# Last attention of a four-layer network: PSUM banks dealt out anew between scores and maxima

### What is the reference?

```python
def _ln_t(v, eps=1e-05):
    m = jnp.mean(v, axis=-1, keepdims=True)
    s = jnp.var(v, axis=-1, keepdims=True)
    return (v - m) / jnp.sqrt(s + eps)
...
    def _L3_attn_ref(x, wq, bq, wk, bk, wv, bv, wo, bo):
        NUM_HEADS = 8
        B, T, D = x.shape
        H = NUM_HEADS
        hd = D // H
        scale = hd ** (-0.5)
        ...
        q = split_heads(x @ wq.T + bq)
        k = split_heads(x @ wk.T + bk)
        v = split_heads(x @ wv.T + bv)
        scores = jnp.einsum('bhqd,bhkd->bhqk', q, k) * scale
        mask = jnp.triu(jnp.ones((T, T), dtype=bool), k=1)
        scores = jnp.where(mask[None, None], jnp.float32(-1000000000.0), scores)
        attn = jax.nn.softmax(scores, axis=-1)
        out = jnp.einsum('bhqk,bhkd->bhqd', attn, v)
        out = out.transpose(0, 2, 1, 3).reshape(B, T, D)
        return out @ wo.T + bo
...
    x = x + _L0_conv_ref(_gn(x), ...)
    x = _L1_conv_ref(x, ...)
    t = _to_tokens(x)
    t = t + _L2_attn_ref(_ln_t(t), ...)
    t = t + _L2_ffn_ref(_ln_t(t))
    t = t + _L3_attn_ref(_ln_t(t), ...)
    t = t + _L3_ffn_ref(_ln_t(t), ...)
```

### What was edited?

The score pairs give up banks 0 to 3 for three single banks, 4 to 6: head number e of the running count uses bank 4 + e % 3. The exp of a pair becomes two instructions, one a head. Each adds one to the count of finished exps, so the counts in the waits double; a pair of scores, which before waited for the exps of the pair two back, now waits for the first exp of the pair just before it. The pieces and the small users take turns on four banks, 0 to 3, and wait for the user four back instead of three back.

```diff
--- before.py
+++ after.py
@@ -1503,7 +1503,7 @@
             return j0 * P, n * P
 
         def first_bank(user):
-            return 4 + slot[user] % 3
+            return slot[user] % 4
 
         def rows_of(v):
             return 3 * GL * GROUPS[units[v][1]][1]
@@ -1552,8 +1552,8 @@
             pe.wait_ge(z.k_rdy, len(picks) // 2)
 
             def take(user):
-                if slot[user] >= 3:
-                    before = users[slot[user] - 3]
+                if slot[user] >= 4:
+                    before = users[slot[user] - 4]
                     pe.wait_ge(frees[before[0]], nth[before])
                 return first_bank(user)
 
@@ -1575,24 +1575,24 @@
                 g, i = units[u]
                 j0, n = GROUPS[i]
                 c0, w = columns(s)
-                e = 2 * s + hp
+                e = 2 * (2 * s + hp)
                 if e >= 2:
                     pe.wait_ge(z.p_rdy, e - 1)
                 diag = mt >= j0
                 for a in range(2):
                     at = PAIR_ROWS * a
-                    ins = nc.tensor.matmul(bank[:, 2 * (e % 2) + a, c0:c0 + w], K[at:at + ROWS + 3, g * NP + hp, mt * P:(mt + 1) * P],
+                    ins = nc.tensor.matmul(bank[:, 4 + (e + a) % 3, c0:c0 + w], K[at:at + ROWS + 3, g * NP + hp, mt * P:(mt + 1) * P],
                                            Q[at:at + ROWS + 3, g * NP + hp, j0 * P + c0:j0 * P + c0 + w], start=True, stop=not diag)
                 if diag:
                     for a in range(2):
-                        ins = nc.tensor.matmul(bank[:, 2 * (e % 2) + a, c0:c0 + P], k.cstb("ident"), k.cstb("maskT"), start=False, stop=True)
+                        ins = nc.tensor.matmul(bank[:, 4 + (e + a) % 3, c0:c0 + P], k.cstb("ident"), k.cstb("maskT"), start=False, stop=True)
                 ins.then_inc(z.st_ps, 1)
 
             def values(s):
                 u, mt = steps[s]
                 g, i = units[u]
                 c0, w = columns(s)
-                pe.wait_ge(z.p_rdy, 2 * (s + 1))
+                pe.wait_ge(z.p_rdy, GL * (s + 1))
                 if mt == 0 and u:
                     pe.wait_ge(z.o_sb, u)
                 for h in range(GL):
@@ -1657,11 +1657,12 @@
                 elif what == "scores":
                     s, hp = x
                     c0, w = columns(s)
-                    e, at = 2 * s + hp, 2 * (2 * s + hp) % RING
-                    act.wait_ge(z.st_ps, e + 1)
+                    e = 2 * (2 * s + hp)
+                    act.wait_ge(z.st_ps, 2 * s + hp + 1)
                     if hp == 0 and GL * s >= RING:
                         act.wait_ge(z.pv, s - RING // GL + 1)
-                    nc.scalar.activation(pr[:, at:at + 2, c0:c0 + w], bank[:, 2 * (e % 2):2 * (e % 2) + 2, c0:c0 + w], ACT.Exp).then_inc(z.p_rdy, 1)
+                    for a in range(2):
+                        nc.scalar.activation(pr[:, (e + a) % RING, c0:c0 + w], bank[:, 4 + (e + a) % 3, c0:c0 + w], ACT.Exp).then_inc(z.p_rdy, 1)
                 elif what == "den":
                     n = span(x)[1]
                     act.wait_ge(z.d_ps, x + 1)
```

### What does the profiler show before the change?

How to read it: one execution, slowest core, us unless ns; L and a number is a source line. 1 busy time by engine, 2 the same in 40 slices (tenths; PEclk the granted TensorE clock), 3 DMA queues, 4 the chain that set the end, 5 groups by cost and what they waited for, 6 DMA issues and landing times. The chain is left out here.

```text
span 10295.1 us, 120965 instructions
## 1 busy us (share of the span) xinstructions
PE 7796.2 (76%) x43454; PEld 3744.6 (36%) x43454; DVE 6842.1 (66%) x12758; ACT 4591.7 (45%) x7390; POOL 2836.7 (28%) x1523
## 2 busy tenths in 40 slices
PE   5777778697777967777786977779677777869674
PEld 2352335323353233523353233532335233532353
DVE  5767586675866768675866758667676758667213
ACT  3533554344543645335543445436353355435321
POOL 4600073101810046000731018100460007310242
PEclk9987899778997989878997889879898789978897
DMA  2010000100001000100001000100001000010025
GB/s 86 1 47 1 13 17 1 47 1 20 10 18 30 1 29 1 47 1 13 17 1 47 1 16 10 28 20 1 23 1 47 1 11 10 1 47 1 26 59 179
DMA packets 144444, 239.50 MB, mean 23 GB/s; under 512 B 38339, under 2 KB 109806, under 8 KB 137296
## 3 DMA queue, kind: packets, MB, share of 16 engines
q1 hardware_dynamic: 108752, 198.01, 6.7%
q0 software_dynamic: 16512, 24.07, 0.8%
q10 hardware_dynamic: 18560, 9.44, 0.3%
HBM read 135.42 MB, written 122.68 MB: 25 GB/s over the span
## 5 line engine op out<-in xcount | busy, mean ns | idle before, releaser
L1712 DVE TENSOR_REDUCE l_attention_mx<-bank 128x1 f32<-128x512 f32 (+3 forms) x2880 | 1765.3, 659 | 654.2 <-PE bank L1566 348.1
L1664 ACT ACTIVATE l_attention_pr<-bank 128x1024 f32<-128x1024 f32 (+3 forms) x1856 | 1414.6, 798 | 1090.8 <-PE bank L1588 614.4
L715 POOL TENSOR_TENSOR l_scan_hc<-l_scan_state,l_scan_cbc 128x960 f32<-128x960 f32 (+1 forms) x640 | 1356.3, 2135 | 140.5 <-DVE l_scan_state L692 133.3
L1566 PE MATMUL bank<-l_attention_K,l_attention_Q 48*128 48x512 f16 (+3 forms) x3200 | 1109.3, 414 | 67.3 <-DVE l_attention_mx L1712 52.0
L623 PE MATMUL bank<-l_scan_hc,cf 128*128 128x480 f32 (+1 forms) x2560 | 1137.6, 564 | 16.5 <-POOL l_scan_hc L715 16.5
L692 DVE TENSOR_TENSOR_SCAN l_scan_state<-bank,l_scan_end,l_scan_u 128x480 f32<-128x480 f32 (+1 forms) x1024 | 1122.2, 1154 | 7.1 <-ACT bank L660 7.1
L1584 PE MATMUL bank<-l_attention_Q,l_attention_K 51*128 51x512 f16 (+3 forms) x3712 | 825.7, 354 | 50.1 <-DMA l_attention_Q<-l_attention_rows 35.7
L1599 PE MATMUL bank<-l_attention_pr,l_attention_V 128*32 128x512 f32 (+3 forms) x7424 | 855.9, 537 | 0.0
L490 POOL MEMSET gpad<- 128x2500 f32 x8 | 17.4, 2181 | 3011.8 <-issue 2965.7
L639 ACT ACTIVATE l_scan_cbc<-bank 128x480 f32<-128x480 f32 (+1 forms) x640 | 354.8, 554 | 816.1 <-POOL l_scan_hc L715 622.6
L953 PEld LDWEIGHTS bank<-l_attention_V,l_attention_pr 128*128 128x128 f32 x5184 | 691.1, 194 | 54.6 <-ACT l_attention_pr L991 3.2
(11 more groups left out here) (349 smaller groups left out, 12775.3 us busy)
## 6 DMA issues: line engine op xcount, KB each, us to landing
dram_parts<-l_attention_hl SPq DMA_DIRECT2D x64, 576.0 KB, 10.5
l_attention_Q<-dram_parts SPq DMA_DIRECT2D x48, 576.0 KB, 7.2
l_attention_K<-dram_parts SPq DMA_DIRECT2D x48, 576.0 KB, 7.8
dram_y<-dram_zero SPq DMA_DIRECT2D x16, 1152.0 KB, 8.2
l_combine_y<-dram_y SPq DMA_DIRECT2D x8, 2304.0 KB, 18.4
dram_buf<-A SPq DMA_DIRECT2D x10, 1188.0 KB, 14.0
l_expert_xe<-dram_buf SPq DMA_DIRECT2D x48, 247.5 KB, 3.1
X<-in_x SPq DMA_DIRECT2D x16, 576.0 KB, 8.4
```

What stands on the lines that cost most here:

```text
L715: nc.gpsimd.tensor_tensor(hc[:, s % LAG, :, 0:w], state[:, s % LONG, :, 0:w], mid(cbc[:, s % RING, 0:w], NH2), ALU.mult).then_inc(z.hc_rdy, 1)
L1566: ins = nc.tensor.matmul(bank[:, b, a * n * P:(a + 1) * n * P], Q[at:at + ROWS, r, j * P:(j + 1) * P], K[at:at + ROWS, r, m0 * P:(m0 + n) ...
L1664: nc.scalar.activation(pr[:, at:at + 2, c0:c0 + w], bank[:, 2 * (e % 2):2 * (e % 2) + 2, c0:c0 + w], ACT.Exp).then_inc(z.p_rdy, 1)
L1712: nc.vector.tensor_reduce(mx[:, units[u][0], h0:h0 + 2 * nh - 1:2, j, m0 // GN], bank[:, first_bank((what, x)), 0:nh * n * P].rearrange("p ...
```

### What were the times without the change?

| What | Before |
|---|---|
| time, median of three | 10292.16 us |
| profiled execution: its time, its span | 10296.93 us, 10295.1 us |
| TensorE, VectorE, ScalarE busy over the span | 76%, 66%, 45% |
| maxima of the pieces, L1712 | 2880 instructions, 1765.3 us busy |
| exps of the scores, L1664 | 1856 instructions, 1414.6 us busy, 1090.8 us idle before them |
| weight loads of the pieces, L1566 | 1003.7 us idle before them, 722.7 us of it put down to the maxima of L1712 |

### What did the forecast say?

TensorE was taken to set the pace: 41 us an image lost to score waits, less 10 won by the fourth bank, net 31, 250 us over eight images, giving 10530 us, range 10370 to 10690.

### What happened to the run time?

The kernel now needs 3.5% more time.

The change made the kernel slower: 10665.69 us, median of four runs (10627.59 to 10684.71), against 10296.86 us for the kernel before on the same chip; ratio 1.0352, 95% interval 1.0319 to 1.0386. That is 369 us, 46 us for each of the eight images.

What follows compares the result with a forecast made beforehand.

Steps and rivals of the forecast that it cites:

- TensorE sets the pace, and most of its waits for the maxima are not real ones: In the changed stage, TensorE matmuls busy 327.56 of 357.00 us in the last image; the loading side mostly idles behind value matmuls.
- a bound of 29 us an image on the fourth bank: Fourth bank for the pieces: wins back at most the 29 us an image TensorE really stands still; 10 us counted.
- The second pair of a step has to wait for the first exp of the first pair, and TensorE stalls in between: Score pairs in a full-width step: about 1.29 us from pair to pair, TensorE stalling near 0.45 us.
- Some 6 us on narrower steps: Stalls between score pairs in steps narrower than full width: some 6 us an image.
- The sum: Loss of 41 us an image from score waits less 10 from the fourth bank: net 31, 250 us over eight.
- The doubled exps fall mostly into ScalarE's idle time: Two exps a pair on ScalarE: 168 ns more a full pair, near 39 us an image, mostly hidden in its idle time.
- The full-width term: TensorE stalls near 0.45 us between the pairs of each of 56 full-width steps: 25 us an image.
- The 10 us for the end of the stage: End of the stage, where pieces run out: about 10 us more lost an image.
- The way to the other side: VectorE's lateness delays TensorE; wider ring recovers 15 us an image, pieces fill new waits: about 10170 us; faster side 0.11.

### Why was the prediction right in its direction and short in its size?

The main cause of the slowdown from 10297 to 10666 us is that, with three single score banks, a pair of scores can start only when the first exp of the pair just before it has ended. With the old banks, the split exps and this one wait added, the kernel took 10790.28 us; with the split exps and without the wait, 10327.81 us. The wait costs 462 us, the split 29 us, and the fourth bank for the maxima wins back 139 us (10804.63 us without it). The wait costs twice: TensorE stands still in each step, and in the stretches that follow its granted clock falls to half. With the gaps filled by matmuls whose result nobody reads, the kernel without the fourth bank took 10621.07 us instead of 10804.63. Below, "blocks" are the stage's ten query blocks in the order in which they run; the fifth and sixth have 256 queries and 18 steps each, the others 512 queries.

- **TensorE sets the pace, and most of its waits for the maxima are not real ones: right.** Before the change 722.7 us of idle time of the weight loads are put down to the maxima, but the matmuls of the pieces themselves idled for 52.0 us on that account:

```profile
L1566 PE MATMUL bank<-l_attention_K,l_attention_Q 48*128 48x512 f16 (+3 forms) x3200 | 1109.3, 414 | 67.3 <-DVE l_attention_mx L1712 52.0
```

  The prediction put a bound of 29 us an image on the fourth bank and counted 10 us. It won 139 / 8 = 17 us by the medians; in the third image 8.9 us (first four blocks 166.70 to 157.80 us, granted clock 0.81 to 0.83). The difference goes with the granted clock of the first four blocks in the other images, for which the prediction had no term.
- **The second pair of a step has to wait for the first exp of the first pair, and TensorE stalls in between: right, in place and mechanism.** For a full-width step 1.29 us from pair to pair and a stall near 0.45 us were forecast. In the eighth block of the third image after the change, at full clock:

```profile
3680.53 0.60 PE L1584 MATMUL bank<-l_attention_Q,l_attention_K 51*128 51x512 f16 x2
...
3681.82 0.39 PE L1584 MATMUL bank<-l_attention_Q,l_attention_K 51*128 51x512 f16 x2 [0.69 <-ACT l_attention_pr L1665]
```

  The second pair starts 1.29 us after the first, as forecast, and TensorE stood still for 0.69 us of it in this step. The block as a whole, with the split alone and then after the change:

```profile
3564.20:3597.10 32.90, 31.08 (x226) 10.77 (x224) 16.16 (x32) 23.47 (x51) 0.00 (x0) 1.00 0.01 2
```

```profile
3681.20:3718.00 36.80, 31.91 (x224) 10.94 (x224) 16.03 (x32) 24.59 (x52) 0.00 (x0) 1.00 0.01 1
```

  (The columns are start:end, length, busy time of TensorE, its weight loads, VectorE, ScalarE and GpSimd, the granted clock, DMA share and GB/s.) It took 36.80 us in place of 32.90, both at full clock: 0.33 us more for each of its 12 steps, 9 of them full-width.
- **"Some 6 us on narrower steps": this is the step that failed.** The two blocks of 256 queries, 36 steps in the third image, went from 58.60 to 96.60 us, 38 us more. A narrow step has a shorter exp (0.380 us against 0.594), but in most of these steps no pieces fill its gap: in the timeline of such a step after the change both pieces come with the first pair, and TensorE then stands still for 0.47 us until the exp has ended. So a narrow step loses about as much as a wide one even at full clock. The fifth block with the split alone, and then after the change in the seventh image, where the clock stayed up for the whole block:

```profile
3466.40:3495.20 28.80, 27.96 (x286) 9.73 (x287) 24.16 (x41) 22.54 (x75) 0.00 (x0) 1.00 0.01 2
```

```profile
8519.40:8554.90 35.50, 28.85 (x280) 9.42 (x280) 24.77 (x41) 24.41 (x75) 0.00 (x0) 1.00 0.01 1
```

  That is 6.7 us more, and in the block after the change TensorE's matmuls stood still for 6.5 us until exps ended: 0.37 us a step, or some 13 us for the two narrow blocks, as an estimate from this one.
- **The sum had no term for the clock.** The rows of the two narrow blocks in the third image, before and then after, and from the latter trace two stretches more:

```profile
3464.80:3492.90 28.10, 27.43 (x282) 9.99 (x280) 23.69 (x41) 20.55 (x38) 0.00 (x0) 1.00 0.01 2
3492.90:3523.40 30.50, 28.91 (x283) 10.19 (x280) 24.64 (x46) 20.82 (x39) 0.00 (x0) 0.94 0.01 1
```

```profile
3533.00:3577.30 44.30, 37.90 (x280) 10.12 (x280) 24.89 (x41) 24.33 (x74) 0.00 (x0) 0.71 0.00 1
3577.30:3629.60 52.30, 47.22 (x280) 11.29 (x280) 26.06 (x46) 24.18 (x76) 0.00 (x0) 0.50 0.00 1
...
3540.70:3551.20 10.50, 8.13 (x91) 2.48 (x87) 8.14 (x13) 7.68 (x25) 0.00 (x0) 0.99 0.01 2
...
3554.60:3646.80 92.20, 82.92 (x474) 20.72 (x476) 42.51 (x74) 43.28 (x124) 0.00 (x0) 0.50 0.00 1
```

  Before, TensorE was busy for 27.43 of 28.10 us and kept the full 2.4 GHz. After, with the gaps, it was busy for 8.13 of 10.50 us, and soon after ran for 92.20 us at 0.50, its 1.2 GHz level, through the sixth block and into the seventh. When the clock falls differs from image to image: the fifth block took 44.30 us in the third and 35.50 us in the seventh, with the same instructions. Two extra matmuls in each gap of the last six blocks brought their clock from 0.78 to 0.99 and the kernel from 10804.63 to 10621.07 us, 184 us, although they compute nothing that is used. With them the two narrow blocks took 75.30 us, so at least 96.60 - 75.30 = 21 of their 38 us went with the clock; the added matmuls' own cost is still in the 75.30. The Trainium skill, "TensorE: Matmul & The Clock Gate", section "A second HAM failure mode: psum-queue depth-cycling", tells of a matmul loop that cycles through PSUM banks and idles briefly and often between its groups, and so has its clock fall again and again. This trace agrees: idle spells of 0.47 or 0.48 us, in five of the six steps in the stretch of 10.50 us, stand ahead of 92.20 us at half clock; the clock is then full again in the eighth and ninth blocks and 0.86 in the tenth.
- **The doubled exps fall mostly into ScalarE's idle time: right.** The split alone cost 0.24%, 29 us. The forecast of 168 ns a pair, 39 us an image, was too high even as busy time: it rose by 107 / 8 = 13 us with the split alone and by 181 / 8 = 23 us after the change. Exps that follow each other overlap: in the trace after, four of 256 columns took 1.42 us against 4 x 0.380 = 1.52 us.
- **The size.** 250 us were forecast and 369 measured. Per image the wait and the split cost 58 + 4 us against 41, the fourth bank gave 17 against 10. The full-width term, 0.45 us for all 56 full steps of an image, was too high in the first four blocks, whose pieces fill a part of the new waits. The third and the eighth block have the same 12 steps, and both ran at full clock in the third image after the change; with 63 matmuls of pieces in the third block and 25 in the eighth, TensorE stood still for exps for 2.0 and 4.0 us. The time of the first four blocks did not rise with the wait (166.70 us in the third image with it, 169.90 with the split alone), but the granted clocks differ there, 0.81 and 0.73. Where both kernels ran at full clock the third block took 42.8 us with the wait against 41.3, the fourth 47.8 against 45.0: 4.3 us for 22 full steps, in place of 9.9. The 10 us for the end of the stage did not come either: the last two blocks together took 35.0 us in the third image after the change against 29.9 with the split alone, 5.1 us more in all. Too much in these terms, and far too little in the narrow blocks and the clock, leaves the wait short by 17 us an image. That the time still lies within the stated range is partly luck: the fourth bank won 17 us an image where 10 were counted, and with 10 the kernel would have taken about 10804.63 - 80 = 10725 us, above the range of 10370 to 10690.
- **The way to the other side**, a VectorE whose lateness delays TensorE, with the wider ring winning more than the wait loses, did not come about; the ring won about what that case gave it, 17 us for 15, but the pieces did not fill the new waits of the last six blocks.

### What carries over to other kernels?

Before a buffer is taken from one ring to widen another, write down for each ring which finished work a new item waits for, and how far back that lies: a wait for the pair two back that became a wait for the first half of the pair just before cost 462 us here, while one bank more on the other side won 139. A gap on TensorE counted twice here: once for its length, and again where the granted clock fell behind it, so the price of a new stall is to be taken at both clock levels. A stall should be costed block by block, since work that fills it in one block is missing in the next.

### What was not expected of the hardware?

Work that nobody uses made the kernel faster: 152 matmuls more an image, 128x512, took the last six blocks of the third image from 228.50 to 206.70 us, with the granted clock at 0.99 instead of 0.78. The gap that they fill is only 0.47 us long in the step shown.
